# Cross-attention scores in 64-row halves for two heads, with the rotation summed on GpSimd

**Profiler page.** How to read it: one execution, slowest core, us unless ns; L and a number is a source line. 1 busy time by engine, 2 the same in 40 slices (tenths; PEclk the granted TensorE clock), 3 DMA queues, 4 the chain that set the end, 5 groups by cost and what they waited for, 6 DMA issues and landing times.

```text
span 1129.9 us, 15651 instructions
## 1 busy us (share of the span) xinstructions
PE 1011.4 (90%) x4957; PEld 499.8 (44%) x4957; DVE 868.5 (77%) x1413; ACT 602.1 (53%) x989; POOL 139.8 (12%) x132
## 2 busy tenths in 40 slices
PE   3989999998999999999999999998002999999998
PEld 2545666664744444444444444443000444444443
DVE  6788879755788898877688889999899955445551
ACT  5466677756333233333899996766799322111220
POOL 1345565653000000000000000000000000000000
PEclk9989999999999999999999999999555999999999
DMA  9963979577676556668888862232996545444440
GB/s 280 281 145 80 232 170 207 151 167 144 192 189 181 164 179 192 183 225 248 258 304 289 299 235 112 111 148 114 249 362 223 187 186 186 161 161 155 144 160 37
DMA packets 197602, 217.26 MB, mean 192 GB/s; under 512 B 141234, under 2 KB 150706, under 8 KB 195378
## 3 DMA queue, kind: packets, MB, share of 16 engines
q1 hardware_dynamic: 196736, 216.57, 63.0%
q10 hardware_dynamic: 818, 0.13, 0.1%
HBM read 106.56 MB, written 76.55 MB: 162 GB/s over the span
## 4 chain that ended last, share of the span: by engine, by line
PE 85%; issue 8%; DVE 4%; ACT 1%; DMA 1%; POOL 0%; POOLq 0%; ACTq 0%; DVEq 0%
PE bank L1314 42%; PE bank L1387 19%; PE bank L1261 7%; PE bank L1232 6%; PE bank L1406 3%; PE bank L1249 2%; PE bank L1247 2%; PE bank L1325 1%; PE bank L1197 1%; PE bank L1202 1%; PE bank L1244 1%; DMA arena<-in_L_xattn_rms_scale 1%; DVE arena L397 0%; DVE arena L537 0%; ACT arena L985 0%
## 5 line engine op out<-in xcount | busy, mean ns | idle before, releaser
L1314 PE MATMUL bank<-arena 128*128 (+1 forms) x2232 | 481.9, 379 | 0.0
L1314 PEld LDWEIGHTS bank<-arena 128*128 128x128 f16 x2232 | 218.4, 98 | 263.1
L1387 PE MATMUL bank<-arena 128*128 128x512 f16 x1008 | 217.7, 379 | 0.0
L1113 ACT ACTIVATE arena<-bank,arena 128x512 f32<-128x512 f32 x180 | 124.7, 701 | 153.4 <-PE bank L1314 122.9
L1387 PEld LDWEIGHTS bank<-arena 128*128 128x128 f16 x1008 | 98.6, 98 | 118.9
L1178 ACT ACTIVATE arena<-arena 128x1024 int16<-128x1024 f32 x42 | 48.3, 1149 | 160.0 <-DMA arena<-up_scratch 130.7
L900 DVE SCALAR_TENSOR_TENSOR arena<-arena 128x1024 int16<-128x1024 int16 x47 | 60.2, 1280 | 73.7 <-ACT arena L1178 73.3
L1197 PE MATMUL bank<-arena 128*128 128x512 f16 (+1 forms) x45 | 14.9, 489 | 88.6 <-DVE arena L864 83.0
L1232 PE MATMUL bank<-arena 128*128 128x512 f16 x384 | 90.3, 387 | 3.4 <-DVE arena L537 3.4
L1261 PE MATMUL bank<-arena 128*128 128x512 f16 x384 | 87.6, 379 | 0.0
L1427 POOL PARTITION_ALL_REDUCE arena<-arena x6 | 3.6, 594 | 602.5 <-DVE arena L746 259.6
(11 more groups left out here) (205 smaller groups left out, 1277.3 us busy)
## 6 DMA issues: line engine op xcount, KB each, us to landing
arena<-up_scratch SPq DMA_DIRECT2D x84, 512.0 KB, 5.0
gate_scratch<-arena SPq DMA_DIRECT2D x48, 512.0 KB, 3.8
arena<-gate_scratch SPq DMA_DIRECT2D x48, 512.0 KB, 4.9
up_scratch<-arena SPq DMA_DIRECT2D x48, 512.0 KB, 3.6
h_scratch<-arena SPq DMA_DIRECT2D x8, 1024.0 KB, 5.4
arena<-h_scratch SPq DMA_DIRECT2D x8, 1024.0 KB, 4.9
arena<-in_x SPq DMA_DIRECT2D x7, 1024.0 KB, 10.9
out<-arena SPq DMA_DIRECT2D x7, 1024.0 KB, 4.4
```

Source lines behind the costliest of these rows:

```text
L1113: nc.scalar.activation(STG[:, k % 3, o % 2, :], banks[o % MM][:, :], ACT.Copy, scale=(u_undo if up else g_undo)[:, o:o + 1]).then_inc(stg_ ...
L1314: last = nc.tensor.matmul(banks[o % MM][:, :], W[:, W_AT[o], a, k, :], XT[:, cx, x_part, k, :], start=i == 0, stop=i == 3 * KD - 1)
L1387: last = nc.tensor.matmul(banks[par * TPC + tt][:, :], part[:, par, o, tt * P:(tt + 1) * P], WD[:, o // KD, :, a, o % KD, :], start=i == 0 ...
```

**Old kernel.**

- time, median of 3 runs: 1133.89 us (1132.9 to 1135.38)
- the profiled execution: 1131.75 us, span 1129.9 us
- PE busy, share of the span: 1011.4 us, 90%
- DVE / ACT / POOL busy: 868.5 / 602.1 / 139.8 us
- setup (to about 80 us), PE busy from 60 to 70 us: 8.82 us at a granted clock of 0.66
- attention, 110 to 150 us: PE / DVE / ACT / POOL busy: 40.00 / 33.02 / 30.61 / 24.01 us
- handover to the feed-forward, 270 to 280 us: PE busy: 5.59 us
- feed-forward, from about 290 us: PE nearly always busy

**Computes.**

```python
# x: (2, 2048, 512), ctx: (2, 128, 512); 4 heads of 128, one shared key and value head
q = rope(einsum('BTD,NDH->BTNH', rmsnorm(layernorm(x)), q_w), positions 128..) * 128 ** -0.5
k, v = einsum('BSD,cKDH->cBSKH', rmsnorm(ctx), kv_w);  k = rope(k, positions 0..127)
# rope: x1, x2 = halves of the head's 128; concat[x1*cos - x2*sin, x2*cos + x1*sin]
logits = where(mask, q @ k.T, -2.38e38)
x = x + tanh(g_xattn) * (softmax(logits) @ v @ out_w)
# then a gated feed-forward of width 1536: every tensor is rounded to 16 bits by its
# own maximum over the whole tensor, the weights to 4 bits by blocks of 32
x = x + tanh(g_ffn) * ffn(layernorm(x))
```

**Modification.** The columns of the query weights are ordered on the host so that a query product holds the first (or the second) halves of two heads, one head in partitions 0 to 63 and the other in 64 to 127. VectorE still multiplies each by cosine and sine, and GpSimd now subtracts and adds the products of two such instructions, which gives the rotated queries of two heads. The scores of a head are then two f32 products of 64 rows; those of the two heads use the upper and the lower 64 rows in turn and write different banks. Two tiles are scored at once, their maxima are taken by one instruction over two banks, and the mask is added by products of 64 rows. The order of work in the setup and in the handover to the feed-forward changes too: tables, exponentials and normalisations come in another order, the table of the square root is loaded earlier, and the transposed rows of the first chunk are copied in two parts.

```diff
-        QCS = view(72 * KB, [2, 2, NH, CHUNK], F32)
-        QC, QS = QCS[:, 0], QCS[:, 1]
+        RQ = view(72 * KB, [2, NH // 2, 2, CHUNK], F32)
+        TQ = view(88 * KB, [2, 4, CHUNK], F32)
...
-                posted(nc.vector.tensor_copy(KR2[:, :, 0:HH], r2))
-                posted(nc.vector.tensor_scalar(KR2[:, :, HH:], r1, -1.0, None, ALU.mult))
+                posted(nc.vector.tensor_copy(KR[:, :, HH:], r1))
+                posted(nc.vector.tensor_copy(KR2[:, :, HH:], r2))
...
-            def row_max(m):
-
-                dve.wait_ge(scores_ready, at(m))
-                dve.wait_ge(exp_ready, at(m - 2))
-                nc.vector.tensor_reduce(NMX[:, m % 2, :], bank4[score_bank(m)], axis=AX.X, op=ALU.max,
+            def row_max(i):
+
+                dve.wait_ge(scores_ready, at(2 * i + 1))
+                dve.wait_ge(exp_ready, at(2 * i - 3))
+                nc.vector.tensor_reduce(NMX[:, i % 2], pair_of_banks(i), axis=AX.X, op=ALU.max,
                                         negate=True).then_inc(max_ready, 1)
...
-                    dve.wait_ge(scores_ready, at(c * TPC - TPC - 1))
-                nc.vector.scalar_tensor_tensor(QCS[:, :, par, n, :], banks[QB[h % 2]][:, :].unsqueeze(1).broadcast_to([P, 2, CHUNK]),
+                dve.wait_ge(rot_ready, at(h // 2 - 2))
+                both = TQ[:, h // 2 % 2, 1:3, :] if n % 2 else TQ[:, h // 2 % 2, 0:4:3, :]
+                nc.vector.scalar_tensor_tensor(both, banks[QB[h % 2]][:, :].unsqueeze(1).broadcast_to([P, 2, CHUNK]),
                                                q_undo, TAB[:, par], ALU.mult, ALU.mult).then_inc(roped, 1)
...
+                    if t % 2 == 0:
+                        row_max(t // 2)
...
+                    scored = bank4[pair_banks(m // 2)[n % 2]][:, m % 2 * 2 + n // 2, :]
+                    last = nc.scalar.activation(EX[:, m % 2, n, :], scored, ACT.Exp,
+                                                bias=col4(NMX[:, m // 2 % 2, n % 2], m % 2 * 2 + n // 2), accum_out=RSUM[:, m % 2, n:n + 1])
...
+                if TILES - 1 in softmax_at(m):
+                    nc.scalar.activation(ca, ident[:, 0:BATCH], ACT.Sqrt)
...
-                nc.scalar.activation(XT[:, 0, :, :, n * P:(n + 1) * P],
-                                     banks[TURN_B[n]][:, :].bitcast(F16).rearrange("p (a k t) -> p a k t", a=2, k=KD),
-                                     ACT.Copy).then_inc(ld_xt[n], 16)
+                both = banks[TURN_B[n]][:, :].bitcast(F16).rearrange("p (a k t) -> p a k t", a=2, k=KD)
+                cols = slice(n * P, (n + 1) * P)
+                nc.scalar.activation(XT[:, 0, 0, :, cols], both[:, 0], ACT.Copy).then_inc(high_turned, 1)
+                nc.scalar.activation(XT[:, 0, 1, :, cols], both[:, 1], ACT.Copy).then_inc(ld_xt[n], 16)
...
-            def scores(m):
-
-                c, par, tt, b = place(m)
-                pe.wait_ge(roped, at(c * NH + NH - 1))
-                if bank_before(m) is not None:
-                    pe.wait_ge(exp_ready, at(bank_before(m)))
-                bank = score_bank(m)
-                nc.tensor.matmul(bank4[bank], ONES, MBR[:, b].unsqueeze(1).broadcast_to([P, NH, CTX]),
-                                 start=True, stop=False)
-                for n in range(NH):
-                    nc.tensor.matmul(bank4[bank][:, n, :], QC[:, par, n, tt * P:(tt + 1) * P], KT[:, b, 0, :],
-                                     start=False, stop=False)
-                    last = nc.tensor.matmul(bank4[bank][:, n, :], QS[:, par, n, tt * P:(tt + 1) * P], KT[:, b, 1, :],
-                                            start=False, stop=n == NH - 1)
-                last.then_inc(scores_ready, 1)
+            def scores(i):
+
+                c, par, tt, b = place(2 * i)
+                pe.wait_ge(rot_ready, at(2 * c + 1))
+                if pair_before(i) is not None:
+                    pe.wait_ge(exp_ready, at(2 * pair_before(i) + 1))
+                for half, bank in enumerate(pair_banks(i)):
+                    rows = slice(half * (P // 2), (half + 1) * (P // 2))
+                    nc.tensor.matmul(bank4[bank], ONES[rows], MBR[rows, b].unsqueeze(1).broadcast_to([P // 2, 4, CTX]),
+                                     start=True, stop=False)
+                for e in range(2):
+                    cols = slice((tt + e) * P, (tt + e + 1) * P)
+                    for pr in range(2):
+                        for r in range(2):
+                            for half, bank in enumerate(pair_banks(i)):
+                                rows = slice(half * (P // 2), (half + 1) * (P // 2))
+                                last = nc.tensor.matmul(bank4[bank][:, 2 * e + pr, :], RQ[rows, par, pr, r, cols],
+                                                        KT[rows, b, r, :], start=False, stop=(e, pr, r) == (1, 1, 1))
+                last.then_inc(scores_ready, 2)
...
-                for a, x_part in ((0, 0), (0, 1), (1, 0)):
+                pe.wait_ge(high_turned, 2 * half + 2)
+                for a, x_part in ((0, 0), (1, 0), (0, 1)):
+                    if x_part:
+                        pe.wait_ge(ld_xt[2 * half], 16)
+                        pe.wait_ge(ld_xt[2 * half + 1], 16)
...
+            pe.wait_ge(ld_wg[0], 4 * 16)
+            pe.wait_ge(roped, at(TILES - 2))
+            keep_running(30, W[:, 0, 0, 0, :], W[:, 0, 0].rearrange("p k c -> p (k c)"), 0)
             pe.wait_ge(half_ident, 1)
             pe.wait_ge(h_ready, at(TILES - 1))
-            pe.wait_ge(ld_wg[0], 4 * 16)
-            pe.wait_ge(steps, marks["x_row"])
-            keep_running(8, W[:, 0, 0, 0, :], W[:, 0, 0].rearrange("p k c -> p (k c)"), 0)
             row_to_columns(0)
             keep_running(3, W[:, 0, 0, 0, :], W[:, 0, 0].rearrange("p k c -> p (k c)"), 0)
             row_to_columns(1)
             keep_running(3, W[:, 0, 0, 0, :], W[:, 0, 0].rearrange("p k c -> p (k c)"), 0)
+            half_product(0, 0)
             row_to_columns(2)
-            pe.wait_ge(ld_xt[0], 16)
-            pe.wait_ge(ld_xt[1], 16)
...
-            pool.memset(MBR, 0.0).then_inc(idents, 1)
...
+                nc.gpsimd.tensor_scalar(MBR, MU8, 1.0, -MASK_FILL / (P // 2), ALU.subtract, ALU.mult).then_inc(gsteps, 1)
...
+            def rotate(g):
+
+                c, pr = divmod(g, 2)
+                pool.wait_ge(roped, at(2 * g + 1))
+                if pr == 0:
+                    pool.wait_ge(scores_ready, at(c * TPC - TPC - 1))
+                t = TQ[:, g % 2]
+                nc.gpsimd.tensor_tensor(RQ[:, c % 2, pr, 0, :], t[:, 0, :], t[:, 2, :], ALU.subtract)
+                nc.gpsimd.tensor_tensor(RQ[:, c % 2, pr, 1, :], t[:, 1, :], t[:, 3, :], ALU.add).then_inc(rot_ready, 1)
...
-            for n in range(TPC, 2 * TPC):
-                row_low(n)
+            pool.wait_ge(steps, marks["kr"])
+            row_low(TPC)
+            row_low(TPC + 1)
+            rotate(0)
+            row_low(TPC + 2)
+            row_low(TPC + 3)
+            rotate(1)
+            normalise(0)
+            probs_low(0)
+            normalise(1)
             row_low(2 * TPC)
             row_low(2 * TPC + 1)
-            normalise(0)
-            probs_low(0)
+            rotate(2)
             row_low(2 * TPC + 2)
-            normalise(1)
             row_low(2 * TPC + 3)
             probs_low(1)
             for m in range(TILES):
                 if m + ROW_AHEAD < TILES:
                     row_low(m + ROW_AHEAD)
+                if m + HEAD_AHEAD < TILES and (m + HEAD_AHEAD) % 2:
+                    rotate((m + HEAD_AHEAD) // 2)
...
-            row_turned(2 * TPC)
-            row_turned(2 * TPC + 1)
-            probs_turned(0)
+            sp.wait_ge(asteps, AS["kt1"])
+            sp.dma_start(W_RAW[0], gate_src[0]).then_inc(ld_w[0], 16)
             sp.wait_ge(roped, at(NH - 1))
             sp.dma_start(TAB[:, 0], rope_q[2]).then_inc(ld_tab[0], 16)
-            row_turned(2 * TPC + 2)
-            row_turned(2 * TPC + 3)
-            sp.wait_ge(asteps, AS["kt1"])
-            sp.dma_start(W_RAW[0], gate_src[0]).then_inc(ld_w[0], 16)
+            probs_turned(0)
+            for n in range(2 * TPC, 3 * TPC):
+                row_turned(n)
...
-def score_bank(m):
-
-
-    return (2, 3, 4)[m % 3] if m < FOUR_FROM else (7, 2, 3, 4)[(m - FOUR_FROM) % 4]
-
-
-def bank_before(m):
-
-
-    same = [t for t in range(m) if score_bank(t) == score_bank(m)]
+def pair_banks(i):
+
+
+    return (2, 3) if i < 4 or i % 2 else (4, 5)
+
+
+def pair_before(i):
+
+
+    same = [t for t in range(i) if pair_banks(t) == pair_banks(i)]
     return same[-1] if same else None
...
+def pairs_at(m):
+
+
+    return [i for i in range(2, TILES // 2) if m == (2 * i - 3 if i < TILES // 2 - 1 else 2 * i - 4)]
...
-    given += [("q_rows", np.ascontiguousarray(q_w.transpose(2, 1, 0, 3))),
+    given += [("q_rows", np.ascontiguousarray(q_w.transpose(3, 2, 0, 4, 1, 5)).reshape(P, KD, NH, HD)),
```

(88 more changed lines are left out.)

**Estimate beforehand.** It took TensorE to bound the attention stage at 7.18 us per tile. Gains of 16 us on 25 tiles, 1 on the last, 1.28 and perhaps 1 at the handover, 1 in setup, about 20 us, gave 1114 us, range 1100 to 1132.

**Effect.** New time over old: 1.0163, so slower.

| kernel | time, median | ratio to the kernel before, 95% interval |
|---|---|---|
| before | 1134.48 us | |
| changed | 1151.36 us (1150.37 to 1151.9) | 1.0163, 1.0139 to 1.0186 |

The change makes the kernel 1.6% slower. The profiled execution has a span of 1149.6 us against 1129.9 us, 19.7 us more. The difference arises in the attention stage: the first half product of the feed-forward starts at 307.00 us instead of 288.04, 19.0 us later, and the rest of the span differs by 0.7 us.

The account below looks back on a forecast made before the run.

Parts of the forecast that it names:

- TensorE sets the pace of the attention stage: Attention stage: the chain between output products of neighbouring tiles, 7.18 us apart, is TensorE alone.
- 64-row passes run side by side: Attention scores: if array halves overlap, scores and masks take about 1.0 us instead of 2.0, TensorE 6.2 us per tile.
- 0.65 us per tile: Attention stage: gain taken per tile over 25 full tiles, 16 us, allowing for VectorE at 6.4 and GpSimd at 5.5 us.
- A sum on GpSimd, put at 1.1 us: Attention stage: one 128x512 addition or subtraction per tile, about 1.1 us, raises GpSimd from 4.4 to 5.5 us per tile.
- the rotation as a danger: Attention: passes do not overlap and rotation delays probabilities, output products wait 0.25 us per tile, 1140 us; slower: chance 0.14.
- The table load: Handover to the feed-forward: the table load of 1.28 us leaves the chain.
- the split copies and the earlier filler products: Handover to the feed-forward: these two together give perhaps 1 us more.
- The setup: Setup, where VectorE and ScalarE hand work to each other: put at 1 us gained.
- the later stages stay: Stages after attention and handover: no change in time expected.

**Why the prediction was wrong.**

The main cause: the rotation sums on GpSimd stand on the path from VectorE's last multiplication (by cosine and sine) of a chunk to the first scores of that chunk, and that path had only about 2 us to spare. Two sums of 1.27 us come behind the multiplication, the second of 2.74 us in one case, and once per chunk TensorE stalls until they are done. The multiplication itself comes late. VectorE has row statistics and weight scales ahead of it, and since the normalisation and so the exponentials queue behind the sums, VectorE also waits longer for exponentials: 40.6 us from 90 to 290 us, against 24.9 with the short sums and 17.5 before.

With the sums cut short, to 8 of 512 columns from the third chunk on, every wait and all other work kept, the kernel took 1129.1 us instead of 1151.4, and TensorE's wait for the rotation fell from 13.1 to 2.2 us. With the full sums moved later on GpSimd, the kernel took 1157.1 us (directly behind the normalisation) and 1164.8 us (last), with waits of 25.6 and 40.4 us. With eleven VectorE instructions of the row statistics left out of the changed kernel for tiles 16 to 31, that wait fell from 7.8 to 2.2 us over the three stalls that they preceded and stayed at 4.02 us at the fourth. So the sums cost the 22 us. How these divide between the sums' own length on the path, the later multiplication and GpSimd's load is not separated by these runs; the two moved rotations show the path at equal load.

Point by point:

- That TensorE sets the pace of the attention stage, with 7.18 us per tile, was right for the kernel before. With the same eleven VectorE instructions left out, its time stayed at 1134.0 us, ratio 1.0005.
- That 64-row passes run side by side and halve the time of the scores was right: 1.06 us per tile instead of 2.0, and steps between stalls of 6.4 us on average, near the 6.2 us stated.
- The step that failed is the next one, that 0.65 us per tile would be left as gain. It came from the busy times of the engines, VectorE 6.4 us and GpSimd 5.5 us per tile, and put the wait of the scores for the rotation at nothing. GpSimd's load did stay under the period; what counted was how late one multiplication comes once per chunk and what follows it. From tile 4 to tile 24 sixteen steps gave back 12.6 us, and four long ones cost 28.7: a loss of 16 us where 0.65 us per tile had been put as a gain. A sum on GpSimd, put at 1.1 us, took 1.27 us as a rule and 2.78 us in three cases; two of the three lie in the long steps and can add about 1.5 us each there, little against the 28.7.
- The prediction named the rotation as a danger, by way of delayed probabilities and 1140 us, and only together with passes that do not overlap. The passes do overlap, and the delay that counts goes into the scores. Nor does another order of rotation and normalisation mend it: with the rotation behind the normalisation the kernel took 6 to 13 us more, though VectorE's waits for exponentials fell to 29.3 and 10.2 us.
- The gain on TensorE was also over-stated for itself. With half of the score products left out of the kernel before, and nothing else changed, it took 1126.2 us, 0.7% or 8 us less, where 0.65 us on 25 tiles would be 16 us. In that run the transposing transfers came late: TensorE was idle for 12.2 of 150 us, 11.1 of them for transfers, where the kernel before had it idle for none.
- The table load was expected to leave the chain. It did not: it moved in front of the last tile's probabilities, 1.28 us there. Still the handover became shorter, from the end of the last output product to the first half product 9.5 us (297.54 to 307.00) instead of 12.4 (275.62 to 288.04). Which of the moved table load, the split copies and the earlier filler products brought that was not tested.
- The setup was put at 1 us gained. The output product of tile 4 starts 1.5 us later (104.31 against 102.79 us).
- That the later stages stay was right: 0.7 us of the difference is theirs.

Open: whether the pairing of tiles has a cost of its own, and whether one more query product of lead would hide the rotation; neither was tried. The cost of the pairing can hardly be large: the kernel with the short sums has it and took 0.3% less than the kernel before, and the kernel before with half of its score products has neither pairing nor sums and took 0.7% less. The setup and the handover differ between the two as well.

**What to carry to other kernels.**

An engine that is 60 to 70% busy can still stand on the critical path. Before an instruction is handed to an idle engine, find its consumer's slack at the worst place of the loop (here the last multiplication of a chunk, 2 us ahead of need), not on average. Look also at what queues behind the new instruction on its engine, here the normalisation. To see what a faster engine can bring, leave half of its work out and time that first.

**What the runs showed of the hardware.**

A GpSimd addition of 128x512 with a median of 1.27 us took 2.77 to 2.78 us in three cases of twelve, each where it met the same VectorE instruction (L590); the other nine took 1.26 to 1.29 us. Two of the three lie in long steps, at 142.59 and 239.86 us, and make the wait of the scores up to 1.5 us longer there. From the changed kernel's timeline at the third case, the instructions of GpSimd and VectorE that matter:

```profile
190.02 1.27 POOL L1468 TENSOR_TENSOR arena<-arena 128x512 f32<-128x512 f32 x1 [2.49 <-DVE arena L547]
...
190.73 2.18 DVE L590 TENSOR_TENSOR arena<-arena 128x1536 int16<-128x1536 f32 x1
...
191.26 2.78 POOL L1469 TENSOR_TENSOR arena<-arena 128x512 f32<-128x512 f32 x1
```

The addition ends 1.13 us after VectorE's L590 does (194.04 against 192.91), a little less than its usual 1.27 us, as if it had only begun then. The Trainium skill (SBUF — State Buffer, "SBUF: two separate sides") says that a VectorE instruction with two inputs in SBUF and a GpSimd instruction that reads SBUF exclude each other: the one that starts first keeps the shared ports for its whole length. Both instructions here are of that kind, and this trace agrees.

A long wait of TensorE can cost again afterwards. The query product of the changed kernel behind a wait of 4.21 us took 4.44 us for twelve passes instead of 2.75, and from 139.2 to 143.6 us the granted clock is 0.61 on average, between the levels of 1.2 and 2.4 GHz, where the kernel before has 1.00 for the whole of 110 to 260 us:

```profile
139.20:143.60 4.40, 4.40 (x12) 1.45 (x12) 4.37 (x8) 3.13 (x13) 2.23 (x2) 0.61 0.06 6
```

TensorE had been idle for 1.85 us and then, after one output product, for 4.21 us. After the wait of 1.85 us alone that output product took 2.76 us, no more than elsewhere.
